# Row maxima of two score tiles in one VectorE instruction over two adjacent PSUM banks

## What was changed

The S banks are now four, in two tensors of two adjacent banks each, and one tensor_reduce writes the maxima of two heads (q = 0 and 1) of one tile. Whatever takes S banks singly, the gate and the transposed-back output, now counts as two of them, so that pairs stay aligned. One bank holds the output; the first output matmul of a group waits for the copy of the group before, and ScalarE's copy stands ahead of the exponentials of its slot instead of behind them. The second part of the split of the maxima stands after at most one step of other work instead of after the next reduce.

```diff
@@ -186,7 +186,7 @@
     elif kind == "proj":
         s = NT // 2
     elif kind == "gate":
-        s = 1
+        s = 2
     elif kind in ("fc1", "mlp1"):
         t = stage[4] - stage[3]
     elif kind == "fc2":
@@ -201,7 +201,7 @@
     if turns_pair(stage) is not None:
         t += 1
     if finishes(stage)[1] == 2:
-        s += 1
+        s += 2
     return s, t
 
 
@@ -287,8 +287,10 @@
         def sem(name):
             return ctx.enter_context(nc.semaphore(name))
 
-        banks = [ctx.enter_context(nc.psum_tensor(f"bank{i}", [P, 512], F32)) for i in range(8)]
-        S_BANKS, T_BANKS, O_BANKS = banks[0:3], banks[3:6], banks[6:8]
+        S_PAIRS = [ctx.enter_context(nc.psum_tensor(f"pair{i}", [P, 2, 512], F32)) for i in range(2)]
+        S_BANKS = [pair[:, k, :] for pair in S_PAIRS for k in range(2)]
+        banks = [ctx.enter_context(nc.psum_tensor(f"bank{i}", [P, 512], F32)) for i in range(4)]
+        T_BANKS, O_BANK = banks[0:3], banks[3]
         NS, NTB = len(S_BANKS), len(T_BANKS)
 
 
@@ -955,8 +957,8 @@
                 elif kind == "gate":
                     b = stage[1]
                     bank = take(s_at)
-                    V.tensor_copy(lg[:, :, :], bank[:, 0:NT * E].rearrange("p (t e) -> p t e", e=E)).then_inc(s_free, 1)
-                    dve.wait_ge(s_free, s_at + 1)
+                    V.tensor_copy(lg[:, :, :], bank[:, 0:NT * E].rearrange("p (t e) -> p t e", e=E)).then_inc(s_free, 2)
+                    dve.wait_ge(s_free, s_at + 2)
 
                     me = lg[:, :, :].unsqueeze(3).to_broadcast([P, NT, E, E])
                     other = lg[:, :, :].unsqueeze(2).to_broadcast([P, NT, E, E])
@@ -1037,16 +1039,18 @@
 
                     pair, odd = (NH * stage[1] + u) // 2, u % 2
                     half = pair % 2
-                    for k in range(NT):
-                        bank = take(s_at + k)
-                        q, tile = tile_of(u, k)
-                        V.tensor_reduce(nmax[:, half, q * NT + tile:q * NT + tile + 1], bank[:, :], AX.X, ALU.max,
-                                        negate=True).then_inc(s_free, 1)
-                        if k == 0 and not odd and u:
+                    ending = not odd and u
+                    for k in range(2):
+                        dve.wait_ge(s_full, s_at + 2 * (k + 1))
+                        _, tile = tile_of(u, 2 * k)
+                        V.tensor_reduce(both(nmax, half)[:, :, tile], S_PAIRS[(s_at // 2 + k) % 2][:, :, :], AX.X,
+                                        ALU.max, negate=True).then_inc(s_free, 2)
+                        if k == 0 and ending:
                             split_max_first(pair - 1, s_at)
-                        elif k == 1 and not odd and u:
+                            advance()
                             split_max_second(pair - 1)
-                        else:
+                            continue
+                        for _ in range(2):
                             advance()
                             if stage[1] and u < B * NH // 2:
                                 advance()
@@ -1059,17 +1063,17 @@
                     gn = HG * stage[1] + g
                     dve.wait_ge(p_used, NT * (gn + 1))
                     dve.wait_ge(s_full, turned_back(gn - 2))
-                    V.tensor_copy(oT[:, gn % 2, :], O_BANKS[gn % 2][:, :]).then_inc(o_copied, 1)
+                    V.tensor_copy(oT[:, gn % 2, :], O_BANK[:, :]).then_inc(o_copied, 1)
                 if k == 2:
 
                     b, hg = g // HG, g % HG
-                    at = S_AT[i + 1] - 1
+                    at = S_AT[i + 1] - 2
                     o = take(at)[:, :].rearrange("p (t g w) -> p t g w", t=NT, g=G)
                     link(V.reciprocal(rec[:, :, :], o[:, :, :, HD]))
                     dst = oN[b][:, :, hg * G * HD:(hg + 1) * G * HD].rearrange("p t (g d) -> p t g d", d=HD)
                     V.tensor_tensor(dst, o[:, :, :, 0:HD], rec[:, :, :].unsqueeze(3).to_broadcast([P, NT, G, HD]),
-                                    ALU.mult).then_inc(s_free, 1)
-                    dve.wait_ge(s_free, at + 1)
+                                    ALU.mult).then_inc(s_free, 2)
+                    dve.wait_ge(s_free, at + 2)
 
         @block.scalar
         def _(act):
@@ -1201,6 +1205,13 @@
                     bring_table(ACT.Gelu_apprx_tanh)
                 if stage == ("max", B, UNIT_LEAD - 1):
                     bring_table(ACT.Exp)
+                g, k = finishes(stage)
+                if k == 1 and kind == "slot":
+                    gn = HG * stage[1] + g
+                    act.wait_ge(p_used, NT * (gn + 1))
+                    if gn >= 2:
+                        act.wait_ge(s_full, turned_back(gn - 2))
+                    A.activation(oT[:, gn % 2, :], O_BANK[:, :], ACT.Copy).then_inc(o_copied, 1)
                 if kind == "slot":
 
                     _, n0, g, k = stage
@@ -1220,13 +1231,6 @@
                     bank = take(T_AT[i + 1] - 1)
                     A.activation(mT[:, pair % 2, :], bank[0:MPARTS * 2 * NT, 0:P // 2].bitcast(BF16), ACT.Copy)\
                         .then_inc(t_free, 1)
-                g, k = finishes(stage)
-                if k == 1 and kind == "slot":
-                    gn = HG * stage[1] + g
-                    act.wait_ge(p_used, NT * (gn + 1))
-                    if gn >= 2:
-                        act.wait_ge(s_full, turned_back(gn - 2))
-                    A.activation(oT[:, gn % 2, :], O_BANKS[gn % 2][:, :], ACT.Copy).then_inc(o_copied, 1)
             for n, (b, tiles) in enumerate(((0, slice(0, NT)), (1, slice(0, NT // 2)), (1, slice(NT // 2, NT)))):
                 act.wait_ge(x_ready, n + 1)
                 act.dma_start(out[b].rearrange("(t p) c -> p t c", p=P)[:, tiles, :],
@@ -1257,11 +1261,11 @@
 
                 gn = HG * n0 + g
                 b, h0 = g // HG, G * (g % HG)
-                if k == 0 and gn >= 2:
-                    pe.wait_ge(o_copied, gn - 1)
+                if k == 0 and gn:
+                    pe.wait_ge(o_copied, gn)
                 pe.wait_ge(t_free, T_AT[WHERE[("slot", n0, g, k)]] + G)
                 for j in range(G):
-                    ins = M.matmul(O_BANKS[gn % 2][OW * j:OW * (j + 1), :], Va[b][:, k, h0 + j, :],
+                    ins = M.matmul(O_BANK[OW * j:OW * (j + 1), :], Va[b][:, k, h0 + j, :],
                                    probs[:, k % 2, j, :], start=(k == 0), stop=(k == NT - 1), skip_group_check=True)
                 ins.then_inc(p_used, 1)
 
@@ -1374,7 +1378,7 @@
                         M.matmul(bank[:, k * E:(k + 1) * E], h[:, at], wgate[:, :], start=True, stop=False)
                         ins = M.matmul(bank[:, k * E:(k + 1) * E], s[:, at], stacked("gate", 0, E),
                                        start=False, stop=True)
-                    ins.then_inc(s_full, 1)
+                    ins.then_inc(s_full, 2)
                 elif kind in ("fc1", "mlp1"):
                     b = stage[1]
                     h, s = hT["b"][b], hS["b"][b]
@@ -1466,10 +1470,10 @@
                 if k == 2:
                     gn = HG * stage[1] + g
                     pe.wait_ge(o_copied, gn + 1)
-                    bank = fill_s(S_AT[i + 1] - 1)
+                    bank = fill_s(S_AT[i + 1] - 2)
                     for q in range(NT):
                         ins = M.transpose(bank[:, q * P:(q + 1) * P], oT[:, gn % 2, q * P:(q + 1) * P], ident[:, :])
-                    ins.then_inc(s_full, 1)
+                    ins.then_inc(s_full, 2)
 
 
 # ---- launch: one core; inputs and outputs as the reference has them ----
```

## What the kernel has to compute

```python
h = _modulate(_ln(x), sh_msa, sc_msa)
qkv = (h @ w_qkv + b_qkv).reshape(B, N, 3, nh, hd).transpose(2, 0, 3, 1, 4)
q, k, v = (qkv[0], qkv[1], qkv[2])
attn = jax.nn.softmax(jnp.einsum('bhqd,bhkd->bhqk', q, k) * hd ** (-0.5), axis=-1)
o = jnp.einsum('bhqk,bhkd->bhqd', attn, v).transpose(0, 2, 1, 3).reshape(B, N, C)
o = o @ w_proj + b_proj
x = x + g_msa[:, None, :] * o
...
gate_logits = xf @ w_gate
```

## Baseline

| | before |
|---|---|
| median of 3 runs | 418.57 us (414.5 to 419.59) |
| profiled execution | 420.18 us, span 418.4 us |
| TensorE matmuls busy | 360.5 us, 86% |
| VectorE busy | 294.6 us, 70% |
| ScalarE busy | 218.6 us, 52% |
| mean granted TensorE clock | 0.947 of full speed |

### Profiler output for the unedited kernel

The page is one execution under the profiler, slowest core; times in us unless marked ns, Lnnn a source line. Parts: engine busy times, 40 slices in busy tenths (PEclk is TensorE's granted clock), DMA queues, the critical chain, the costliest instruction groups (busy, mean ns, idle before and its releaser), DMA issues.

```text
span 418.4 us, 6374 instructions
## 1 busy us (share of the span) xinstructions
PE 360.5 (86%) x2087; PEld 157.6 (38%) x2087; DVE 294.6 (70%) x839; ACT 218.6 (52%) x441; POOL 118.9 (28%) x218
## 2 busy tenths in 40 slices
PE   7799989887967888999999988769968898788996
PEld 4454322222223232685847535312312223122555
DVE  7973879999879824373598166795976998952733
ACT  1443149886766864406163221336765887686330
POOL 5429995877655200000000001110243221110000
PEclk9999969999889997999999999957997999999999
DMA  7035843287000000000002330000342000000001
GB/s 188 8 94 133 191 94 106 95 235 226 2 1 0 3 0 2 0 2 1 2 0 66 108 83 3 1 0 0 78 113 66 5 2 0 3 0 2 1 2 56
DMA packets 20843, 20.63 MB, mean 49 GB/s; under 512 B 6933, under 2 KB 17674, under 8 KB 20810
## 3 DMA queue, kind: packets, MB, share of 16 engines
q1 hardware_dynamic: 14206, 17.20, 14.9%
q0 software_dynamic: 4960, 2.17, 2.8%
q10 hardware_dynamic: 1644, 0.85, 0.7%
HBM read 15.84 MB, written 4.14 MB: 48 GB/s over the span
## 4 chain that ended last, share of the span: by engine, by line
PE 51%; DVE 31%; DMA 6%; issue 4%; ACT 4%; SPq 2%; POOL 1%; DVEq 0%; ACTq 0%
DVE nmax L1043 17%; PE bank L1406 10%; PE bank L1264 9%; PE bank L1390 8%; PE bank L1434 5%; PE bank L1453 3%; PE bank L1416 3%; ACT prob L1214 2%; DMA Qs<-mT 2%; DMA Qs<-qk_parts 2%; PE bank L1393 2%; PE bank L1471 2%; DVE hN L749 1%; PE bank L1440 1%; DVE stats L734 1%
## 5 line engine op out<-in xcount | busy, mean ns | idle before, releaser
L1043 DVE TENSOR_REDUCE nmax<-bank 128x1 f32<-128x512 f32 x256 | 164.4, 682 | 38.7 <-PE bank L1434 37.9
L1214 ACT ACTIVATE prob<-bank 128x512 f32<-128x512 f32 x256 | 134.4, 602 | 50.0 <-PE bank L1453 43.5
L1434 PE MATMUL bank<-Ks,Qs 54*128 54x512 bf16 x256 | 87.5, 408 | 31.3 <-DVE nmax L1043 23.6
L1453 PE MATMUL bank<-Qs,Ks 56*128 56x512 bf16 x256 | 88.1, 411 | 11.1 <-ACT prob L1214 5.9
L658 POOL DMA_DIRECT2D Qs<-mT x48 | 26.8, 559 | 218.6 <-ACT mT L1221 216.4
L1264 PE MATMUL bank<-prob,Va 128*32 128x512 f32 x512 | 76.0, 670 | 0.1
L1434 PEld LDWEIGHTS bank<-Ks,Qs 54*128 54x128 bf16 x256 | 20.1, 95 | 107.0 <-DVE nmax L1043 81.2
L1195 ACT ACTIVATE big<-bank 128x512 f32<-128x512 f32 (+1 forms) x46 | 27.5, 597 | 59.1 <-PE bank L1393 59.1
L1406 PE MATMUL bank<-w,big 128*128 128x144 f32 (+1 forms) x320 | 43.8, 303 | 0.4 <-DVE nmax L1043 0.4
L1406 PEld LDWEIGHTS bank<-w,big 128*128 128x128 f32 (+1 forms) x320 | 37.5, 189 | 5.8 <-DVE nmax L1043 1.0
L1390 PE MATMUL bank<-hTb,w 128*128 128x512 f32 x72 | 37.0, 595 | 0.0
(11 more groups left out here) (175 smaller groups left out, 444.0 us busy)
## 6 DMA issues: line engine op xcount, KB each, us to landing
qk_parts<-prob SPq DMA_DIRECT2D x8, 192.0 KB
mod<-modulation SPq DMA_DIRECT2D x5, 288.0 KB, 5.2
Ks<-qk_parts SPq DMA_DIRECT2D x12, 108.0 KB
Qs<-qk_parts SPq DMA_DIRECT2D x24, 54.0 KB
Qs<-qk_parts SPq DMA_DIRECT2D x36, 36.0 KB
w<-in_L_cond_w_dram SPq DMA_DIRECT2D x3, 432.0 KB, 5.9
w<-in_L_cond_w_dram SPq DMA_DIRECT2D x4, 288.0 KB, 2.9
qk_parts<-staged SPq DMA_DIRECT2D x4, 192.0 KB
```

What stands on the lines that cost most here:

```text
L1043: V.tensor_reduce(nmax[:, half, q * NT + tile:q * NT + tile + 1], bank[:, :], AX.X, ALU.max, negate=True).then_inc(s_free, 1)
L1214: A.activation(probs[:, k % 2, j ^ 1, :], bank[:, :], ACT.Exp, scale=SCALE).then_inc(t_free, 1)
L1434: M.matmul(bank[:, :], Qs[b][rows, p, tile * P:(tile + 1) * P], Ks[b][rows, p, :], start=True, stop=True).then_inc(s_full, 1)
L1453: M.matmul(bank[:, :], Ks[b][rows, p, k * P:(k + 1) * P], Qs[b][rows, p, :], start=True, stop=True).then_inc(t_full, 1)
```

## On the chip

Slower: a run takes 0.93% more time than it did.

The changed kernel took 421.26 us (median of 20 runs, 418.4 to 424.2), the kernel before beside it 418.57 us (20 runs, 413.8 to 422.87). The ratio is 1.0093 with a 95% interval of 1.0060 to 1.0126: slower by just under 1%, where 412 us had been forecast. The ratios leave out runs more than 1.5% above the fastest of their own kernel, so they are not the quotients of the medians; over all 20 runs of each kernel the quotient of the means is 1.0062.

A forecast was written before the change was run, and what follows sets the result against it. The prediction took a loop of TensorE and VectorE in the attention slots to bound the kernel. From 418.6 us it subtracted 4.6 us for paired reduces and 2 us for the fourth bank: 412 us, 8 in 10 between 405 and 419 us.

The forecast's parts named there:

- the output part: Single output bank and ScalarE's 0.63 us copy one slot earlier, in the attention slots: should cost little, no time subtracted or added.
- the fourth bank: Attention slots: one more bank for the maxima's scores lets TensorE run further ahead, 2 us, a tenth of 23.6 us idle.
- VectorE's saving: Maxima in the attention slots: 128 paired reduces at 1.22 us against 1.30 us for two, 10 us of VectorE's time.
- 4.6 us of it would stay on the path: Maxima's reduces hold 17% of the chain, 71 us or 57 pairs; at 0.08 us saved each, the path gains 4.6 us.
- The rival named for a slower kernel: Paired reduce waits for both matmuls, frees banks late: 52 slots later, 10 us, about 422 us; no separate chance given.
- The half sentence behind that rival: Attention slots: time goes above the rival's 422 us if ScalarE also waits at the earlier output copy; no size given.

## Review

### Why the prediction was wrong

The forecast was 412 us, with 405 to 419 us as the range. The kernel took 421.26 us against 418.57 us, ratio 1.0093 (1.0060 to 1.0126), so the sign was wrong too.

- **The main cause of the loss: the early output copy on ScalarE.** The prediction said that the output part, one bank in place of two and the copy one slot earlier, "should cost little", since the next output matmul already stands behind an exponential that follows the copy. That is the step that failed. What it left out is that ScalarE works in order. At its new place the copy stands ahead of the first exponential of its slot (four score tiles of each kind and their exponentials), which frees the score bank that TensorE waits for, and pushes it back by 0.39 to 0.48 us, once for each of 14 groups of heads. The early copy alone, put into the kernel before with both output banks kept, made it 1.23% slower (ratio 1.0123, 1.0062 to 1.0184). In the changed kernel, the copy moved behind the first exponential brought the ratio from 1.0093 to 1.0017 (0.9975 to 1.0059). The whole output part, put into the kernel before, measured 1.0166 (1.0095 to 1.0237); a cost of the single bank beside the copy's is not clear of the noise, so the reasoning about the bank may have held.
- **A second cost of the same size: the fourth bank brought a wait that the prediction did not have.** It was forecast to give 2 us. It did more than that to the wait it aims at, TensorE's for the maxima, which fell from 23.6 to 11.1 us. But 7.1 us came back as a longer wait for the split of the maxima into two bf16 parts, which VectorE makes and TensorE transposes (1.1 to 8.2 us at the matmul). This wait is there also with the maxima reduced bank by bank (9.6 us), and with that and the split in its old place (8.2 us), while at three banks the weight load of the transpose waited 11.8 us in place of 30.3 us; so it came with the bank. With the split put ahead of the first reduce, it fell to 1.3 us, and the changed kernel came to a ratio of 1.0000 (0.9961 to 1.0039). So either repair, that of the copy or that of the split, makes up for the loss; both together were not run, nor was the earlier split in the kernel before.
- **VectorE's saving was forecast at twice its size.** A reduce over two banks was put at 1.22 us and took 1.221 us. But two single reduces were put at 1.30 us, which is the length of two that stand alone. In a row they start every 0.62 us, so two take 1.24 us of the engine, and pairs start every 1.18 us (four in a row took 4.75 us). Forecast were 10 us less of VectorE's time. Its busy time fell by 5.1 us, from 294.6 to 289.5 us; against single reduces with all else as changed (295.3 us) it is 5.8 us less.
- **That 4.6 us of it would stay on the path was wrong.** The share of the chain times the saving assumes that the path stays where it is. The reduces' share fell from 17% to 11%, but time in which an engine waited for nothing that the profile shows (4% to 9%) and the score matmuls (8% to 11%) took it over. With the reduces taken singly again and nothing else undone, the kernel measured 1.0112 (1.0064 to 1.0160), the same as the changed kernel within the uncertainty.
- **The rival named for a slower kernel was priced too high, and is not ruled out.** It held that a reduce that waits for two matmuls and frees two banks at once costs 10 us. Against single reduces with all else the same, VectorE's wait for scores before the reduces was 41.0 in place of 37.1 us, and that of TensorE's matmuls for the maxima 11.1 in place of 5.7 us. Read off at one granted clock, the fused form is some 2.5 us slower. In the measured time this does not show, since the kernel with single reduces was granted the lowest clock of all, 0.930. The half sentence behind that rival, that ScalarE's earlier copy could add to it, pointed at the cause and was given no price.
- **Most of the loss shows as clock.** The changed kernel's 20 runs have a mean granted clock of 0.944. The kernel before had 0.948 to 0.954 in its three later series, and 0.01 of clock goes with 2.9 us. At equal clock the two kernels lie 0.5 us apart, with 0.6 us of uncertainty. With the copy behind the first exponential the clock was 0.953, beside 0.954 of the kernel before. The repairs gain at equal clock too, 2.0 us (copy) and 3.3 us (split), so clock alone does not explain them. Whether the new waits brought the changed kernel's clock down stays open.

### What to carry to other kernels

Before an instruction is moved "only one slot earlier" on an engine with idle time, look at what it then stands ahead of: here 0.4 to 0.5 us before the instruction that frees a bank for TensorE, 14 times, cost 3 to 5 us (at equal clock and as measured), on an engine that is busy half of the time. A saving on one of several engines that hand work round in a loop is not worth its share of the chain; look for the wait that would end second, here the exponentials and the split of the maxima. If a buffer is added so that one engine can run ahead, look at the producers of its next inputs: here a longer wait for the split took back 7.1 of the 12.5 us that the fourth bank saved TensorE's matmuls in waits for the maxima.

### What was not expected of the hardware

A reduce over two adjacent PSUM banks showed no cost at the boundary. From 0.16 us for 16 elements and 0.682 us for 512, 1024 elements would take 1.22 us, and they took 1.221 us, 0.143 us less than two of 512. Back to back the gain is smaller, since reduces overlap: single ones start every 0.62 us, so two take 1.24 us of the engine, and pairs start every 1.18 us, by four of them in a row in the changed kernel (4.75 us, less one of 1.22 us, over three). The Trainium skill (VectorE: DVE Perf Modes, section on the TRN2 errata) says of operands in SBUF that a fixed latency is paid once by a large tile and each time by small ones; the operands here are in PSUM, and the traces show the same kind of fixed part.

```profile
64.70 4.75 DVE L1046 TENSOR_REDUCE nmax<-pair 128x2 f32<-128x1024 f32 x4
```

The granted clock of one and the same kernel ran from 0.935 to 0.955 over 20 runs of the changed kernel, and its time from 424.2 to 418.4 us with it. In the profiled executions it differs by stage. Here are the windows of about the same work, with the clock before the DMA share; the columns are the window, its length, the busy time of TensorE, its weight loads, VectorE, ScalarE and GpSimd with counts, the clock, the DMA share and GB/s. Kernel before:

```profile
119.00:136.00 17.00, 13.90 (x90) 5.08 (x82) 13.37 (x34) 10.98 (x24) 9.45 (x16) 0.93 0.01 1
```

Changed kernel:

```profile
119.00:137.00 18.00, 14.89 (x86) 5.19 (x90) 13.19 (x26) 10.54 (x23) 9.45 (x16) 0.81 0.01 1
```

The same stretch had 0.93 of full speed in one and 0.81 in the other, time spent at 1.2 in place of 2.4 GHz; in the 17 us ahead of it, it was 0.86 and 0.90, the other way round. The Trainium skill (TensorE: Matmul & The Clock Gate, Part 1) says that the gate follows how busy TensorE has recently been, and that one kernel has a different number of matmuls at the slower level from run to run. The mean clocks of one kernel here, 0.935 to 0.955, agree with the second; the first no run here isolates. A difference of 1% between two kernels with such stretches can't be read from one trace of each.
